# Summing keys against normalised rows in a graph layer's node pass

## The edit

The sum over rows of key times value is linear in the value, and the value is the normalised row times a weight matrix. The changed kernel therefore sums key times normalised row (256 columns) and applies the value weights once, after the last tile. Per tile, the value product and its copy out of PSUM go, the key product has 256 columns, and the sums have 257: the column of ones is now kept as a 257th column of xn, set once for all 14 tile slots and overwritten for the last, partly padded tile. Queries and keys now lie side by side in one PSUM bank (p_qk), so that one operation of 512 elements clips both. ScalarE waits for the keys of two tiles before in place of the sums. After the last tile: the sums leave PSUM (kx), are transposed in four pieces, copied out by ScalarE (kxT), multiplied with the value weights (p_vk), and masked as before. p_sum now takes two banks. xn has a row pitch of 257 floats (1028 bytes) in place of 256, in the transposes, in the sums and in the store d_xn.

```diff
-        xn = f.sb("xn", [P, 2, BL, C])
+        xn = f.sb("xn", [P, 2, BL, C + 1])
-        v = f.sb("v", [P, 2, KC, P + 1])
+        kx = f.sb("kx", [P, KC, C])
+        kxT = f.sb("kxT", [P, KC, C])
-        p_q = f.ps("p_q", [P, 2, 512])
+        p_qk = f.ps("p_qk", [P, 2, 2, C])
-        p_kv = f.ps("p_kv", [P, 2, 2, C])
-        p_sum = f.ps("p_sum", [P, KC, P + 1])
+        p_sum = f.ps("p_sum", [P, KC, 512])
+        p_vk = f.ps("p_vk", [P, KC, P])
...
-                sp.dma_start(block_rows(t["d_xn"], i), xn[:, u, :, :]).then_inc(stored[u], 16)
+                sp.dma_start(block_rows(t["d_xn"], i), xn[:, u, :, 0:C]).then_inc(stored[u], 16)
...
+            nc.vector.memset(xn[:, :, :, C:C + 1], 1.0).then_inc(one_s, 1)
+            dve.wait_ge(one_s, 1)
...
-                nc.vector.tensor_scalar(xn[:, u, b, :], x[:, u, b, :], stats.mean(u, b), stats.scale(u, b),
+                if isinstance(m, int) and m == NW - 1:
+                    nc.vector.tensor_copy(xn[:, u, b, C:C + 1], r.valid[:, m:m + 1])
+                nc.vector.tensor_scalar(xn[:, u, b, 0:C], x[:, u, b, :], stats.mean(u, b), stats.scale(u, b),
...
-                nc.vector.tensor_scalar(neg[:, w, 0, :], p_kv[:, w, 0, :], 0.0, None, ALU.min)
-                nc.vector.tensor_scalar(neg[:, w, 1, :], p_q[:, w, 0:C], 0.0, None, ALU.min).then_inc(neg_s, 1)
+                nc.vector.tensor_scalar(neg[:, w, :, :], p_qk[:, w, :, :], 0.0, None, ALU.min).then_inc(neg_s, 1)
...
-                nc.vector.tensor_copy(v[:, w, :, P], r.valid[:, bass.ds(m, 1)].broadcast_to([P, KC]))
...
+            nc.vector.tensor_copy(kx[:, :, :], p_sum[:, :, 0:C]).then_inc(kx_s, 1)
+            dve.wait_ge(vk_s, 1)
...
-                        act.wait_ge(kv_used, m - 1)
-                    nc.scalar.copy(v[:, w, :, 0:P], p_kv[:, w, 1, :].rearrange("p (c n) -> p c n", c=KC)).then_inc(v_s, 1)
-                    act.wait_ge(v_s, m + 1)
+                        act.wait_ge(k_s, m - 1)
...
+            act.wait_ge(kxT_s, KC)
+            for c in range(KC):
+                nc.scalar.copy(kxT[:, c, :], p_t[:, c, :]).then_inc(kxTc_s, 1)
...
-                nc.tensor.matmul(p_sum[:, c, :], zero[:, :], wqkv[:, 0, 0:P + 1], start=(c == 0), stop=False,
+                nc.tensor.matmul(p_sum[:, c, 0:C + 1], zero[:, :], wqkv[:, 0, 0:C + 1], start=True, stop=False,
...
-                    nc.tensor.matmul(p_kv[:, w, :, :], xnT[:, w, c * P:(c + 1) * P], wqkv[:, c, C:3 * C],
+                    nc.tensor.matmul(p_qk[:, w, 1, :], xnT[:, w, c * P:(c + 1) * P], wqkv[:, c, C:2 * C],
...
-                    last = nc.tensor.matmul(p_sum[:, c, :], k[:, w, c * P:(c + 1) * P], v[:, w, c, :],
+                    last = nc.tensor.matmul(p_sum[:, c, 0:C + 1], k[:, w, c * P:(c + 1) * P], xn[:, u, b, :],
...
+            pe.wait_ge(kx_s, 1)
+            for c in range(KC):
+                for o in range(KC):
+                    last = nc.tensor.transpose(p_t[:, c, o * P:(o + 1) * P], kx[:, o, c * P:(c + 1) * P], r.ident[:, :])
+                last.then_inc(kxT_s, 1)
+            pe.wait_ge(kxTc_s, KC)
+            for o in range(KC):
+                for c in range(KC):
+                    last = nc.tensor.matmul(p_vk[:, o, :], kxT[:, c, o * P:(o + 1) * P], wqkv[:, c, 2 * C + o * P:2 * C + (o + 1) * P],
+                                            start=(c == 0), stop=(c == KC - 1))
+            last.then_inc(vk_s, 1)
```

More of the change, by code:

```diff
@@ L447, in node_pass @@
         p_t = f.ps("p_t", [P, 2, C])
-        p_q = f.ps("p_q", [P, 2, 512])
+        p_qk = f.ps("p_qk", [P, 2, 2, C])
         p_h = f.ps("p_h", [P, 2, 512])
-        p_kv = f.ps("p_kv", [P, 2, 2, C])
-        p_sum = f.ps("p_sum", [P, KC, P + 1])
+        p_sum = f.ps("p_sum", [P, KC, 512])
+        p_vk = f.ps("p_vk", [P, KC, P])
         x_in = f.sems("x_in", 2)
         stored = f.sems("stored", 2)
[L454 to L457, removed]
+        (w_in, xn_s, xT_s, xTc_s, mm_s, h_s, h_hi_s, rest_s, h_mid_s, h_lo_s, neg_s, exp_s, k_s, one_s, kv_used, link_s, zero_s,
+         sum_s, kx_s, kxT_s, kxTc_s, vk_s) = (f.sem(s) for s in (
+             "w_in", "xn", "xT", "xTc", "mm", "h", "h_hi", "rest", "h_mid", "h_lo", "neg", "exp", "k", "one", "kv_used",
+             "link", "zero", "sum", "kx", "kxT", "kxTc", "vk"))
         off_in, off_s, xb_s, var_s, rstd_s, pool_link = (
@@ L513, in leave @@
                     dve.wait_ge(kv_used, m - 1)
-                nc.vector.tensor_copy(v[:, w, :, P], r.valid[:, bass.ds(m, 1)].broadcast_to([P, KC]))
                 dve.wait_ge(exp_s, m + 1)
-                nc.vector.scalar_tensor_tensor(q[:, u, b, :], p_q[:, w, 0:C], 0.0, ex[:, w, 1, :],
+                nc.vector.scalar_tensor_tensor(q[:, u, b, :], p_qk[:, w, 0, :], 0.0, ex[:, w, 0, :],
                                                ALU.max, ALU.add)
-                nc.vector.scalar_tensor_tensor(k[:, w, :], p_kv[:, w, 0, :], 0.0, ex[:, w, 0, :],
+                nc.vector.scalar_tensor_tensor(k[:, w, :], p_qk[:, w, 1, :], 0.0, ex[:, w, 1, :],
                                                ALU.max, ALU.add).then_inc(k_s, 1)
@@ L539, in _ @@
             dve.wait_ge(sum_s, 1)
+            nc.vector.tensor_copy(kx[:, :, :], p_sum[:, :, 0:C]).then_inc(kx_s, 1)
+            dve.wait_ge(vk_s, 1)
             for c in range(KC):
-                nc.vector.tensor_tensor(r.kvbd[:, c, 0:P], p_sum[:, c, 0:P], r.headmask[:, :], ALU.mult).then_inc(link_s, 1)
-                nc.vector.tensor_scalar(r.kvbd[:, c, P:P + 4], r.headsel[:, 0:4], p_sum[:, c, P:P + 1], None,
+                nc.vector.tensor_tensor(r.kvbd[:, c, 0:P], p_vk[:, c, :], r.headmask[:, :], ALU.mult).then_inc(link_s, 1)
+                nc.vector.tensor_scalar(r.kvbd[:, c, P:P + 4], r.headsel[:, 0:4], p_sum[:, c, C:C + 1], None,
                                         ALU.mult).then_inc(link_s, 1)
@@ L650, in products, with sums @@
                     for c in range(KC):
-                        last = nc.tensor.matmul(p_q[:, w, o * P:(o + 1) * P], wqkv[:, c, o * P:(o + 1) * P],
+                        last = nc.tensor.matmul(p_qk[:, w, 0, o * P:(o + 1) * P], wqkv[:, c, o * P:(o + 1) * P],
                                                 xnT[:, w, c * P:(c + 1) * P], start=(c == 0), stop=(c == KC - 1))
                 last.then_inc(mm_s, 1)
-            def sums(m, w):
+            def sums(m, w, u, b):
                 pe.wait_ge(k_s, m + 1)
-                pe.wait_ge(v_s, m + 1)
                 for c in range(KC):
-                    last = nc.tensor.matmul(p_sum[:, c, :], k[:, w, c * P:(c + 1) * P], v[:, w, c, :],
+                    last = nc.tensor.matmul(p_sum[:, c, 0:C + 1], k[:, w, c * P:(c + 1) * P], xn[:, u, b, :],
                                             start=False, stop=False, skip_group_check=True)
@@ L671, in body @@
                     if since(m, 1):
-                        sums(m - 1, 1 - w)
+                        sums(m - 1, 1 - w, u if b else 1 - u, (b - 1) % BL)
             turn_tile(0, 0, 0, 0)
             run(pe, NB, 2, body, tail=1)
-            sums(NW - 1, (NW - 1) % 2)
+            sums(NW - 1, (NW - 1) % 2, (NB - 1) % 2, BL - 1)
             for c in range(KC):
-                last = nc.tensor.matmul(p_sum[:, c, :], zero[:, :], wqkv[:, 0, 0:P + 1], start=False, stop=True,
+                last = nc.tensor.matmul(p_sum[:, c, 0:C + 1], zero[:, :], wqkv[:, 0, 0:C + 1], start=False, stop=True,
                                         skip_group_check=True)
             last.then_inc(sum_s, 1)
+            pe.wait_ge(kx_s, 1)
[9 more added lines that the diff above has]
+            last.then_inc(vk_s, 1)
 def mixer(nc, t, r, spare, asr):
```

## The program it belongs to

```python
xn = _layernorm(x)                                  # (12500, 256)
q, k, v = split(xn @ Wqkv.T)                        # 8 heads of 32
q = elu(q) + 1
k = elu(k) + 1
kv = einsum('nshd,nshm->nhmd', k, v)                # sum over all rows s
ksum = sum(k, axis=1)
z = 1 / (einsum('nlhd,nhd->nlh', q, ksum) + 1e-6)
t = einsum('nlhd,nhmd,nlh->nlhm', q, kv, z)
```

## Where the time went without the edit

| | |
|---|---|
| median of 3 runs | 4946.55 us (4940.29 to 4948.57) |
| the profiled execution's own time | 4938.23 us |
| its span | 4936.7 us |
| TensorE (matmul) busy over the span | 3933.4 us, 80% |
| VectorE | 3885.8 us, 79% |
| GpSimd | 2042.9 us, 41% |
| ScalarE | 1672.8 us, 34% |
| granted TensorE clock, mean | 0.889 |
| the node pass | about 45 us to 517 us of the span |

### One profiled run, no edit

The page is one execution under the profiler, slowest core; times in us unless marked ns, Lnnn a source line. Parts: engine busy times, 40 slices in busy tenths (PEclk is TensorE's granted clock), DMA queues, the critical chain, the costliest instruction groups (busy, mean ns, idle before and its releaser), DMA issues. The chain is left out here.

```text
span 4936.7 us, 92173 instructions
## 1 busy us (share of the span) xinstructions
PE 3933.4 (80%) x19772; PEld 2705.5 (55%) x19772; DVE 3885.8 (79%) x8318; ACT 1672.8 (34%) x4609; POOL 2042.9 (41%) x2276
## 2 busy tenths in 40 slices
PE   5999576757787788877787268888888877799999
PEld 4667455534343444434343145666666657688888
DVE  5666577769898988889897989999999999344444
ACT  3444122225565655656565310000000002222222
POOL 3555477767776767676765000000000016122222
PEclk8999787879988988899897579999999985799999
DMA  4555688879898989898988047766655544111111
GB/s 155 196 196 196 222 305 283 279 238 322 288 317 270 324 272 316 284 315 287 308 291 274 9 139 206 209 197 189 183 175 167 163 133 149 63 38 38 38 38 36
DMA packets 449760, 1000.71 MB, mean 203 GB/s; under 512 B 84835, under 2 KB 294047, under 8 KB 449095
## 3 DMA queue, kind: packets, MB, share of 16 engines
q1 hardware_dynamic: 373602, 785.22, 47.5%
q0 software_dynamic: 75312, 212.14, 14.8%
q10 hardware_dynamic: 564, 0.26, 0.0%
HBM read 670.18 MB, written 327.22 MB: 202 GB/s over the span
## 5 line engine op out<-in xcount | busy, mean ns | idle before, releaser
L1195 POOL DMA_INDIRECT edge_ex<-d_h,score_sring x1225 | 1167.1, 953 | 464.5 <-issue 439.9
L1635 PE MATMUL sum_p_o<-sum_x,sum_mm 128*128 128x264 f32 x3936 | 998.5, 397 | 177.5 <-DVE sum_x L1605 158.0
L1635 PEld LDWEIGHTS sum_p_o<-sum_x,sum_mm 128*128 128x128 f32 x3936 | 709.4, 190 | 466.6 <-issue 369.6
L1361 PE MATMUL score_p_hd<-score_hw,score_mt 128*128 128x264 bf16 x4704 | 767.6, 307 | 215.6 <-ACT score_pr L1294 205.6
L1220 DVE TENSOR_TENSOR score_pr<-score_rel,score_p_hd 128x512 f32<-128x512 f32 x980 | 670.1, 684 | 136.1 <-PE score_p_hd L1361 56.6
L1361 PEld LDWEIGHTS score_p_hd<-score_hw,score_mt 128*128 128x128 bf16 x4704 | 435.9, 105 | 520.3 <-issue 254.3
L1288 ACT ACTIVATE score_rel<-score_p_enc 128x512 f32<-128x512 f32 x980 | 585.2, 598 | 198.6 <-PE score_p_enc L1350 194.3
L1744 POOL TENSOR_TENSOR acc_acc<-acc_acc,edge_ex 128x256 f32 (+1 forms) x98 | 78.7, 835 | 1368.8 <-DVE acc_acc L1702 1368.8
L1605 DVE TENSOR_TENSOR sum_x<-sum_hg,edge_ex 128x1024 f32 x492 | 599.5, 1219 | 5.0 <-SPq L1563 2.8
L1227 DVE TENSOR_REDUCE score_red<-score_pr 128x16 f32<-128x528 f32 x784 | 544.9, 695 | 0.0
L1350 PE MATMUL score_p_enc<-score_ew,score_ea 36*128 36x256 bf16 x1960 | 417.2, 297 | 119.4 <-DVE score_mt L1212 56.7
(11 more groups left out here) (257 smaller groups left out, 5290.3 us busy)
## 6 DMA issues: line engine op xcount, KB each, us to landing
sum_hg<-d_g SPq DMA_DIRECT2D x392, 528.0 KB, 3.6
d_g<-edge_ex SPq DMA_DIRECT2D x217, 924.0 KB, 12.7
score_hw<-d_hw SPq DMA_DIRECT2D x392, 198.0 KB
score_dl<-d_loc SPq DMA_DIRECT2D x98, 320.0 KB
edge_ex<-d_h,score_sring POOLq DMA_INDIRECT x1225
d_hw<-node_hsp SPq DMA_DIRECT2D x14, 1386.0 KB, 6.7
score_hwx<-d_hw SPq DMA_DIRECT2D x98, 198.0 KB
node_x<-in_x SPq DMA_DIRECT2D x16, 896.0 KB, 5.8
```

Of the source, the lines that this page charges most:

```text
L1195: nc.gpsimd.indirect_dma_start(hg[:, k, j, :], None, t["d_h"][:, :], bass.IndirectOffsetOnAxis(sring[:, k, j:j + 1], 0)).then_inc(gat[k], 16)
L1361: last = nc.tensor.matmul(p_hd[:, v, k, 0:CX], mt[:, z, e:e + P], table, start=(part == 0), stop=(part == 2))
L1635: last = nc.tensor.matmul(p_o[:, u, 0:CX], mm[:, v, k, :], x[:, v, k, :], start=(k == 0), stop=(k == GT - 1))
```

## Forecast, written ahead of the run

The node pass was taken as bound by TensorE's stream plus one stall per block. Tiles 43.8 plus stalls 6, less 0.5 at the start, gave 49 us: 4946.55 to 4897.5, ratio 0.990; 8 in 10 range 4888 to 4915.

## On the chip

New time over old: 0.9888, so faster.

The changed kernel takes 4890.94 us, median of 4 runs (4880.73 to 4897.08), against 4947.34 for the kernel before in the same comparison (4 runs; the 4946.55 above is of three of them). The ratio is 0.9888, with a 95% interval of 0.9874 to 0.9901: faster by 56 us (55 by the ratio, 49 to 62 by its interval), where 49 was forecast. Its profiled execution has a span of 4879.3 us, 57.4 less than before.

The account below looks back on a forecast made before the run.

Parts of the forecast that it names:

- TensorE's stream bounds the stage: Node pass: TensorE, busy 94.5 of 100 us, sets the time, plus one stall per block of seven tiles.
- Key product 0.864, sums 0.868, tile 3.76: TensorE per tile: key product saves 0.856 us, sums add 0.418, tile 4.20 to 3.76; 43.8 us less over the path.
- No penalty for the odd pitch: Sums and transposes in the node pass: rows starting at odd multiples of 4 bytes cost nothing extra.
- B: Rival, node-pass transposes: weights load at half speed from the odd stride, gain only 27 us, 4919; chance 8%.
- D: Rival, node-pass stores: rows' store three times as long delays the sixth tile, 1.6 us per block, 4918; chance 2%.
- E: Rival, node-pass sums: 257-column moving read at odd pitch runs at half rate, +34 us, 4981; chance 4%.
- The stall, 1.09 us computed, saving 0.45 to 0.47: TensorE's wait behind each block's statistics falls from 1.54 to 1.09 us; 13 blocks save 6 us.
- The start, 0.5 us lost: Before the first transposes: wider zeroing records at half clock cost some 0.5 us, bound 0 to 1.
- The end, hidden: After the last tile: new serial work ends near 504, covered by about 13 us of stores; net zero.
- Stores: Block's stores must land before VectorE's sixth tile: 18.6 us of transfer against 21.8, so hidden with 3.2 us left.
- The sum for the node pass: Whole node pass: 43.8 from tiles plus 6 from stalls, less 0.5 for the start, say 49 us gained.

Follow-up runs that it names:

- value_product_back: Changed kernel with the per-tile value product put back on TensorE alone, into an unused PSUM tile; 4958.10 us, ratio 1.0031 to the kernel before.
- pitch_264: Changed kernel with the normalised rows at a pitch of 264 floats in place of 257; ratio 0.9892 to the kernel before.
- scalar_copy_back: Changed kernel with a 256-element copy out of PSUM put back on ScalarE between clip and exponential; ratio 0.9896 to the kernel before.
- two_clips: Changed kernel with the merged clip of keys and queries split into two operations of 256; ratio 0.9909 to the kernel before.
- before_padded: Kernel before with 24 idle semaphore increments on TensorE at the end of the node pass; ratio 0.9993 to the kernel before.
- before_again: Kernel before, unchanged, measured against itself; ratio 1.0004, node pass end at 518.24.
- no_tail: Changed kernel without the work after the last tile, so value weights are never applied; 4900.78 us, ratio 0.9924 to the kernel before.
- no_tail_padded: Changed kernel without the work after the last tile, with 27 idle semaphore increments replacing the removed instructions; ratio 0.9887 to the kernel before.
- changed_padded_pe: Changed kernel with 24 idle semaphore increments on TensorE at the end of the node pass; 4881.70 us, ratio 0.9887 to the kernel before.

## Afterwards

### Why the prediction was right, step by step

- *TensorE's stream bounds the stage.* Right, shown by value_product_back: +84.7 us of TensorE work less 11 us absorbed gave +73.5, as computed.
- *Key product 0.864, sums 0.868, tile 3.76.* Measured 0.87, 0.87 and 3.76. The old tile repeats every 4.19 rather than 4.20, so a tile gives 0.433 us, 98 of them 42.4 where 43.8 was summed. The price of 256 f32 columns from the chain of another stage held for both.
- *No penalty for the odd pitch.* Right. B is out, since the pair of transposes takes 0.21 us at the odd pitch and 0.22 before; D, since VectorE waits for no store; E would have needed sums at 0.34 a record, and four take 0.87. pitch_264 says the same. (With a pitch of 257 floats half of the 14 tile slots start at an odd multiple of 4 bytes, not most, as the prediction has it.)
- *The stall, 1.09 us computed, saving 0.45 to 0.47.* The old stall of 1.54 shows as 1.38 of idle time, the new one as 1.00. The working had 5.72 us from the end of the products to the next transposes; they take 5.79 (238.03 to 243.82). By the idle time a stall gives 0.38, 13 x 0.38 = 5 where 6 was summed. That the value copy's removal is the main part is shown by scalar_copy_back, and that the merged clip is a small part by two_clips.
- *The start, 0.5 us lost.* This term was wrong. The zeroing records do cost 0.63 us more (59.76 to 61.63 before the first transposes), but from the first record to the hidden products of the second tile the changed kernel takes 6.58 us where the kernel before took 8.78. It gained 2.2 us in a stretch for which the sum has 0.856 - 0.5 = 0.4 (the prediction named up to 0.6 more for the half clock and then left it out). First the kernel before (one record, one window), then the changed one:

```profile
68.54 1.08 PE L644 MATMUL node_p_h<-lin_wall,node_xnT 128*128 128x272 f32 x4
...
64.00:66.00 2.00, 2.00 (x4) 1.01 (x3) 0.00 (x0) 0.00 (x0) 0.00 (x0) 0.50 0.00 0
```

```profile
61.63 0.63 PE L640 MATMUL node_p_t<-all_ident,node_xn 128*128 128x128 f32 x2
...
66.34 1.08 PE L650 MATMUL node_p_h<-lin_wall,node_xnT 128*128 128x272 f32 x4
...
64.00:66.00 2.00, 2.00 (x14) 1.82 (x13) 0.00 (x0) 0.00 (x0) 0.00 (x0) 1.00 0.00 0
```

After 35 us without work TensorE starts, in both, at a granted clock of 0.50 (1.2 GHz). It reaches 1.00 between 66 and 67 us before and between 63 and 64 in the changed kernel. It isn't a fixed gain: in the two other profiles of the kernel before, before_padded and before_again, it comes between 66 and 67 and between 68 and 69, and in the changed kernel with padding on TensorE between 65 and 66. That is most of the scatter of the node pass's end: before_again reaches the second tile's hidden products 0.76 us later than the first profile of before, and ends its node pass 0.72 later. What sets the moment stays open.
- *The end, hidden.* Right, shown by no_tail: the node pass ends at the same time with and without it.
- *Stores.* The forecast let VectorE come to the sixth tile 21.8 us after the load of x is issued; it came after 21.7 (249.10 against a load one block of 27.54 us before the one at 254.91). No wait for a store shows.

The sum for the node pass was 49; it gave 49.25 in one profile and 50.1 in the other pair. The mechanism was right, but agreement to a quarter of a microsecond is luck: the tiles, the stalls and the end gave some 2 us less than summed, and the start as much more. What the prediction lacked was a term for the rest of the program: it took every later stage as fixed to the microsecond. The four runs of the changed kernel, one program, spread over 16 us (4880.73 to 4897.08), and no_tail, whose node pass ends at the same time, came out 18 us slower by the ratios than no_tail_padded. The measured 56 us is 49 from the node pass and about 7 from later stages; the repetition gave 51 by its ratio. How much of the 7 belongs to the changed kernel for good stays open: the mean over the versions says some 5, and the edge sums of the first two pairs of profiles 4 to 6, but those of before_padded and changed_padded_pe on the third chip differ by 2.

### What to carry to other kernels

Read the cost of a pipelined matmul from start to start. Give a saving on the engine that bounds a stage its full worth only where that engine isn't idle anyway: 11 of the 84.7 us of added TensorE work fell into the stalls and cost nothing. An engine that works in one lump (seven statistics in a row) stalls a pipeline that has room for the same work in pieces; spreading it was worth 15 us of the node pass, and nothing was left out for it. When a forecast comes out to the quarter microsecond, check its terms one by one all the same: here two errors of 2 us cancelled. When an edit moves a stage that it doesn't touch, pad the program with idle instructions before believing any story about that stage, and run the padded and the plain version side by side.

### What the runs showed of the hardware that was not expected

With 27 instructions taken from the end of one stage, a loop 550 us later took 1656.6 us in the profile; with idle ones in their place, on another chip, 1628.9. Most of it (21.5 us) appears in five waits of TensorE without a releaser, the longest 8.9 us against 4.8. In that stage the DMA engines are 0.89 to 0.91 busy, and two DMA queues carry packets that the profile calls instruction (282 in the whole of the first profile). That the waits are loads of instructions behind data is one reading, and it is not shown: no run here takes the data traffic away, and the two versions move nearly as many such packets in the stage (233 and 229). The TensorE clock, 0.50 at the stage's first records, reached 1.00 some 4 us after them in the first profile of the changed kernel and 7 in that of the kernel before. And ScalarE's exponential started 0.26 us after an unrelated copy of 0.37 us, but 0.40 after one of the same length that it waited for.
